# Attention with two-bank exponentials, maxima pieces that share banks, and sums and numerators scattered by DMA into a feature-major result

## The edit

- The exponential reads two banks at once: a step wider than 256 columns is done as two units of two heads, a narrower one as one unit of four heads. A group has 20 units in place of 48 exponentials; there are two slots of two banks.
- A bank of the maxima holds as many heads as fit (four of 128 columns, two of 256). Every maximum, the diagonal ones and the others, is now the same masked reduction with a negative scale and a minimum, which writes the negated maximum straight into `mneg`. A second piece of the same row starts from the first one's result.
- GpSimd splits the negated maxima into three bfloat16 parts; one bfloat16 matmul turns all three, and ScalarE copies them out.
- The values carry 16 columns of ones, so that the sum appears on 16 partitions beside the numerators. ScalarE copies both as before; 16 DMA transfers for each group (two halves, four heads, sums and numerators) scatter them into `rs` and `attn`, which has the features on the partitions. VectorE inverts 512 sums on each partition at a time, twice for every two groups (once for each half), and GpSimd multiplies.
- The feed-forward stage copies the feature-major result once and has no `turn_attn`.

```diff
 ROWS = HD * len(Q_PARTS)
 MROWS = 3
-RING = 4
+RING = 3
...
-def chunks_of_head():
+def units_of_group():
     out = []
-    for qt in range(KT):
+    for s, (_, _, _, w) in enumerate(STEPS):
+        out += [(s, (0, 1)), (s, (2, 3))] if 2 * w > QUAD else [(s, (0, 1, 2, 3))]
+    return out
+def pieces_of_group():
+    out = []
+    def fill(qt, k0, w):
+        heads = QUAD // w
+        for j0 in range(0, GH, heads):
+            out.append([(j, qt, k0, w, (j - j0) * w) for j in range(j0, j0 + heads)])
+    for qt in reversed(range(KT)):
         n = P * (qt + 1)
         for k0 in range(0, n, QUAD):
-            out.append((qt, k0, min(QUAD, n - k0)))
+            fill(qt, k0, min(QUAD, n - k0))
     return out
...
+PIECES = pieces_of_group()
+NPIECE = len(PIECES)
+OPS_TO = [sum(len(p) for p in PIECES[:e]) for e in range(NPIECE + 1)]
+NOPS = OPS_TO[-1]
+EARLY = 10
+BESIDE = [2, 2, 2, 1, 3, 1] + [2] * 8 + [2, 2, 2, 1, 3, 1]
+assert len(BESIDE) == NUNIT and sum(BESIDE) == NPIECE
+SLOT_AT = [sum(BESIDE[(NUNIT - EARLY + i) % NUNIT] for i in range(n)) for n in range(NUNIT + 1)]
+TURN_SLOT = 3
+TURN_AT = SLOT_AT[TURN_SLOT]
+BANKS = 3
+assert (NPIECE + 1) % BANKS == 0
...
                 for u in range(2):
-                    dve.memset(vp[:, u, :, :, HD:HD + 1], 1.0).then_inc(filled, 1)
-                    dve.memset(vp[:, u, :, :, HD + 1:], 0.0).then_inc(filled, 1)
+                    dve.memset(vp[:, u, :, :, HD:], 1.0).then_inc(filled, 1)
...
-        mneg = sb("mneg", [P, GH * KT])
-        mrest = sb("mrest", [GH * KT, P])
-        mT = sb("mT", [GH * KT, MROWS, P], BF16)
...
         wscale = sb("wscale", [P, WB])
         winv = sb("winv", [P, WB])
...
+        def beside(k, u, left):
+            ahead, slot = divmod(u + EARLY, NUNIT)
+            if left <= ahead:
+                return None
+            return k + ahead + 1, slot, range(SLOT_AT[slot], SLOT_AT[slot + 1])
+        def bank(u, j):
+            s, heads = UNITS[u]
+            w, i = STEPS[s][3], j - heads[0]
+            per = max(1, QUAD // w) if len(heads) == GH else 1
+            return ST[:, u % SLOTS, i // per, i % per * w:(i % per + 1) * w]
+        def unit(u):
+            s, heads = UNITS[u]
+            w = STEPS[s][3]
+            if len(heads) < GH:
+                return ST[:, u % SLOTS, :, 0:w]
+            return ST[:, u % SLOTS].rearrange("p a c -> p (a c)")[:, 0:GH * w].rearrange("p (j w) -> p j w", j=GH)
...
+                def scatter(b, k, qc):
+                    sp.wait_ge(o_ready, groups(b, k, 2, qc + 2))
+                    if k % 2 == 0:
+                        sp.wait_ge(norm_done, groups(b, k, 1, qc + 1))
+                    g = k % NG
+                    for j in range(GH):
+                        lo, row = 32 * j, 64 * (g % 2) + HD * j
+                        sp.dma_start(rs[row:row + HD, g // 2, qc * QUAD:(qc + 1) * QUAD], oT[lo + HD:lo + 2 * HD, qc]
+                                     ).then_inc(o_out[qc], 16)
+                        sp.dma_start(turned_quad(attn[row:row + HD], quad(b, k, qc), g // 2), oT[lo:lo + HD, qc]
+                                     ).then_inc(o_out[qc], 16)
+                def group(b, k, left):
+                    if not first(b, k):
+                        scatter(b, k - 1, 1)
+                    if not isinstance(b, int):
+                        sp.wait_ge(pv_done, groups(b, k, NSTEP, RING))
+                        load_packed(sp, env, b, k - 1 + NG)
+                        load_values(b, k - 1 + NG)
+                    scatter(b, k, 0)
+                    if left:
+                        maxima(b, k + 1)
                 load_values(0, 0)
...
-                def piece(b, k, slot, j):
-                    g, i = k % NG, GH * slot + j
-                    ch = ORDER[slot]
-                    qt, k0, w = CHUNKS[ch]
-                    if i == 0:
+                def piece(b, k, e):
+                    g = k % NG
+                    if e == 0:
                         pe.wait_ge(qk_in[g], rounds(b, k, 16 * 2 * len(Q_PARTS)))
-                    pe.wait_ge(piece_max, pieces_before(b, k, i + 1))
-                    pe.matmul(MX[i % BANKS][:, 0:w], qp[g][0:ROWS, j, qt * P:(qt + 1) * P],
-                              kp[g][0:ROWS, j, k0:k0 + w], start=True, stop=True).then_inc(piece_ps, 1)
-                def turn_maxima(b, k):
-                    pe.wait_ge(mneg_ready, groups(b, k, 1, 1))
-                    if not first(b, k):
-                        pe.wait_ge(attn_ready, groups(b, k, 2))
-                    pe.transpose(MISC[0:GH * KT, 0:P], mneg[:], ident[:]).then_inc(mT_ps, 1)
...
+                def turn_maxima(b, k, beside):
+                    pe.wait_ge(parts_ready, groups(b, k, 1, 1))
+                    if beside:
+                        pe.wait_ge(piece_max, groups(b, k + 1, NOPS, OPS_TO[TURN_AT - BANKS + 1]))
+                    pe.matmul(MX[TURN_AT % BANKS][0:MROWS * GH * KT, 0:P], mparts[:].rearrange("p r c -> p (r c)"),
+                              identb[:], start=True, stop=True).then_inc(mT_ps, 1)
+                def scores(b, k, u):
+                    s, heads = UNITS[u]
                     qc, kt, q0, w = STEPS[s]
-                    g, i = k % NG, GH * s + j
-                    if i == 0 and first(b, k):
+                    g = k % NG
+                    if u == 0 and first(b, k):
                         pe.wait_ge(ones, NG)
-                    if i == 0:
+                    if u == 0:
                         pe.wait_ge(m_in[g], rounds(b, k, 16 * MROWS))
-                    pe.wait_ge(exp_done, groups(b, k, EXPS, i + 1))
-                    bank = ST[i % BANKS]
-                    diag = q0 == kt * P
-                    mm = pe.matmul(bank[:, 0:w], kp[g][0:ROWS + MROWS, j, kt * P:(kt + 1) * P],
-                                   qp[g][0:ROWS + MROWS, j, q0:q0 + w], start=True, stop=not diag)
-                    if diag:
-                        mm = pe.matmul(bank[:, 0:P], future[:, QUAD - P:], identb[:], start=False, stop=True)
+                    pe.wait_ge(exp_done, groups(b, k, NUNIT, u + 1))
...
+                    for j in heads:
+                        diag = q0 == kt * P
+                        at = bank(u, j)
+                        mm = pe.matmul(at, kp[g][0:ROWS + MROWS, j, kt * P:(kt + 1) * P],
+                                       qp[g][0:ROWS + MROWS, j, q0:q0 + w], start=True, stop=not diag)
+                        if diag:
+                            mm = pe.matmul(at[:, 0:P], future[:, 2 * QUAD - P:], identb[:], start=False, stop=True)
                     mm.then_inc(st_ps, 1)
...
-                def turn_sums(b, k, qc, last=False):
-                    pe.wait_ge(o_ready, groups(b, k, 2, qc + 2))
-                    pe.wait_ge(attn_ready, groups(b, k, 2, qc + 1))
-                    pe.wait_ge(mT_ready, groups(b, k, 1, qc + (0 if last else 1)))
-                    for t in range(TT):
-                        mm = pe.transpose(MISC[:, t * P:(t + 1) * P], oT[:, qc, t * P:(t + 1) * P], ident[:])
-                    mm.then_inc(oT_ps, 1)
...
+                def take_maxima(b, k):
+                    act.wait_ge(mT_ps, groups(b, k, 1, 1))
+                    if not first(b, k):
+                        act.wait_ge(m_in[(k - 1) % NG], rounds(b, k - 1, 16 * MROWS))
+                    act.activation(mT[:], MX[TURN_AT % BANKS][0:MROWS * GH * KT, 0:P], ACT.Copy).then_inc(mT_ready, 1)
...
-                                act.wait_ge(wy_ready, part(b, k) + 1)
-                                act.activation(wm[:], wy[:], ACT.Abs, scale=C_ROUND).then_inc(wm_ready, 1)
-                act.sem_inc(exp_done, BANKS)
+                    for u, (s, heads) in enumerate(UNITS):
+                        w = STEPS[s][3]
+                        if u == 0 or UNITS_TO[s - 1] == u:
+                            act.wait_ge(pv_done, groups(b, k, NSTEP, s + 1))
+                        act.wait_ge(st_ps, groups(b, k, NUNIT, u + 1))
+                        act.activation(pt[:, s % RING, heads[0]:heads[-1] + 1, 0:w], unit(u), ACT.Exp,
+                                       scale=EXP_SCALE).then_inc(exp_done, 1)
...
+                def split_maxima(b, k):
+                    src = mneg[:, k % 2]
+                    ch = Chain(pool, split_step, groups(b, k, 4))
+                    wait_apart(pool, piece_max, groups(b, k + 1, NOPS), fence)
+                    if not first(b, k):
+                        wait_apart(pool, mT_ps, groups(b, k, 1), fence)
+                    ch.link(pool.tensor_copy(mparts[:, 0], src), fence)
+                    ch.link(pool.tensor_tensor(mrest[:, 0], src, mparts[:, 0], ALU.subtract), fence)
+                    ch.link(pool.tensor_copy(mparts[:, 1], mrest[:, 0]), fence)
+                    ch.link(pool.tensor_tensor(mrest[:, 1], mrest[:, 0], mparts[:, 1], ALU.subtract), fence)
+                    pool.tensor_copy(mparts[:, 2], mrest[:, 1]).then_inc(parts_ready, 1)
```

(180 more changed lines are left out.)

166 lines of the change are left out of this document (58 added, 108 removed).

## The computation

```python
xn = layernorm(x) * ln_g + ln_b
q, k, v = split(xn @ w_qkv.T + b_qkv)            # 16 heads of 16
scores = where(causal, q @ k.T / sqrt(16), -inf)
probs = softmax(scores / 0.1) * clip(sigmoid(xn @ w_ent.T + b_ent), 0.1, 2.0)
x = layernorm(x + 0.1 * ((probs @ v) @ w_out.T + b_out))
# feed-forward on FP4 round trips: silu(x @ w_gate.T) * (x @ w_up.T), then @ w_down.T
x = layernorm(x + ffn(x))
```

## The kernel as it stood

| Quantity | Value |
|---|---|
| Median of 3 runs | 2002.63 us (2002.53 to 2007.43) |
| Span of the profiled execution | 2003.4 us |
| PE busy | 1866.4 us (93%) |
| DVE busy | 1572.9 us (79%) |
| ACT busy | 1047.1 us (52%) |
| POOL busy | 534.6 us (27%) |
| Share of 16 DMA engines, hardware queue | 32.8% |

### One profiled run, no edit

One profiled execution on the slowest core, in us unless ns is written; L12 is line 12 of the kernel. 1 busy time (PEld: TensorE's weight loads), 2 busy tenths in 40 slices (PEclk: granted clock), 3 DMA queues, 4 the chain that ended last, 5 costly groups with the idle time before them and its releaser, 6 DMA issues. The chain is left out here.

```text
span 2003.4 us, 40944 instructions
## 1 busy us (share of the span) xinstructions
PE 1866.4 (93%) x10820; PEld 996.3 (50%) x10820; DVE 1572.9 (79%) x4744; ACT 1047.1 (52%) x2217; POOL 534.6 (27%) x553
## 2 busy tenths in 40 slices
PE   7888779999999999999999999967999999999997
PEld 4455414444444434344344344335777777777765
DVE  7767568887978878788788788527888888888875
ACT  3444406676766667666666667743433433343331
POOL 5666520000000000000000000023555465555543
PEclk9989959999999999999999999989999999999998
DMA  5977792343443525253444432010010001001000
GB/s 166 256 196 206 213 199 44 61 71 64 68 70 62 86 46 86 46 86 61 71 65 66 70 62 44 2 40 11 11 43 21 21 21 42 21 21 42 10 11 32
DMA packets 129326, 140.98 MB, mean 70 GB/s; under 512 B 15840, under 2 KB 99936, under 8 KB 129120
## 3 DMA queue, kind: packets, MB, share of 16 engines
q1 hardware_dynamic: 129120, 138.53, 32.8%
HBM read 87.37 MB, written 50.33 MB: 69 GB/s over the span
## 5 line engine op out<-in xcount | busy, mean ns | idle before, releaser
L797 ACT ACTIVATE pt<-st 128x512 f32<-128x512 f32 (+3 forms) x1536 | 661.5, 494 | 380.9 <-PE st L722 296.4
L852 DVE CUSTOM_DVE_ANT_0 masked<-mx,future 128x384 bf16<-128x384 f32 (+3 forms) x1024 | 467.3, 486 | 113.5 <-PE mx L696 110.4
L719 PE MATMUL st<-qp,kp 99*128 99x512 bf16 (+3 forms) x1536 | 506.3, 336 | 29.2 <-issue 22.9
L696 PE MATMUL mx<-kp,qp 96*128 96x512 bf16 (+3 forms) x1536 | 517.6, 342 | 15.9 <-DVEq L956 9.2
L857 DVE TENSOR_REDUCE mxc<-mx 128x1 f32<-128x512 f32 x512 | 318.5, 682 | 61.1 <-PE mx L696 52.5
L737 PE MATMUL oo<-pt,vg 128*32 128x512 f32 (+3 forms) x3072 | 329.3, 501 | 0.2
L719 PEld LDWEIGHTS st<-qp,kp 99*128 99x128 bf16 x1536 | 150.8, 98 | 283.6 <-ACT pt L797 200.0
L696 PEld LDWEIGHTS mx<-kp,qp 96*128 96x128 bf16 x1536 | 152.3, 99 | 207.4 <-DVE mxc L852 62.8
L722 PE MATMUL st<-identb,future 128*128 128x128 bf16 x1024 | 222.9, 224 | 0.0
L833 POOL TENSOR_TENSOR wy<-wraw,winv 128x160 f32<-128x160 f32 x28 | 12.8, 458 | 743.4 <-DVE winv L923 743.4
L1222 PE MATMUL psum<-wdT,hT 128*128 128x256 f32 (+1 forms) x768 | 190.7, 390 | 0.0
(11 more groups left out here) (119 smaller groups left out, 2228.3 us busy)
## 6 DMA issues: line engine op xcount, KB each, us to landing
qk_parts<-parts SPq DMA_DIRECT2D x128, 192.0 KB, 3.0
qp<-qk_parts SPq DMA_DIRECT2D x192, 128.0 KB, 4.1
kp<-qk_parts SPq DMA_DIRECT2D x192, 128.0 KB, 6.6
v_padded<-vp SPq DMA_DIRECT2D x64, 256.0 KB, 4.0
vg<-v_padded SPq DMA_DIRECT2D x32, 512.0 KB, 8.8
xin<-in_x SPq DMA_DIRECT2D x16, 512.0 KB, 4.3
xres<-in_x SPq DMA_DIRECT2D x16, 512.0 KB, 4.2
out<-x SPq DMA_DIRECT2D x16, 512.0 KB, 3.2
```

The costliest lines, as they stand in the source:

```text
L696: pe.matmul(MX[i % BANKS][:, 0:w], qp[g][0:ROWS, j, qt * P:(qt + 1) * P], kp[g][0:ROWS, j, k0:k0 + w], start=True, stop=True).then_inc(pie ...
L719: mm = pe.matmul(bank[:, 0:w], kp[g][0:ROWS + MROWS, j, kt * P:(kt + 1) * P], qp[g][0:ROWS + MROWS, j, q0:q0 + w], start=True, stop=not diag)
L797: act.activation(pt[:, s % RING, j, 0:w], ST[i % BANKS][:, 0:w], ACT.Exp, scale=EXP_SCALE).then_inc(exp_done, 1)
L852: red = dve.tensor_tensor_reduce(out=masked[:, i % BANKS, 0:w], in0=src, in1=future[:, QUAD - w:], scale=1.0, scalar=MASKED, op0=ALU.add, ...
```

## Measured

Run time went up by 6.4%.

The changed kernel takes 2130.18 us (median of 4 runs, 2121.63 to 2138.46) against 2002.79 us (median of 4 runs of the kernel before): ratio 1.0641, 95% interval 1.0604 to 1.0678.

A forecast was written before the change was run, and what follows sets the result against it. The prediction took VectorE to bind attention at about 95% busy; 2003 - 42 (attention) - 15 (feed-forward) + 5 (end of attention) = 1951 us. It predicted 1950 us, 1905 to 2005 eight times in ten.

The forecast's parts named there:

- The inversion's length: VectorE in attention: inverting 512 elements at 7 ns an element costs an estimated 3.7 us, once a group on average.
- The masked reduction: VectorE's row maxima in attention: nearly the same reduction time as before, 687 against 682 ns.
- VectorE binds at about 95% busy, 30.7 us a group: Attention: VectorE sets the pace, 1.3 us less a group, 42 us over 32 groups.
- The forecast need of 29 us of VectorE a group: Attention: VectorE loses an estimated 2.5 us of its 26.9 us, gains accumulator reads and the inversion, so needs about 29.
- the 32 us that the forecast started from: Attention before the change: two divisions per group ran 25 times in 400 us, so a group takes about 32 us.
- The strongest way to slower: Attention: the 3.7 us inversion blocks maxima, in-order PE stops; 2 us lost a group against 1.3 saved, about 2020 us.
- The DMA scatter itself is off the path: Attention: the scatter's buffers are needed again only a group later, so it adds no time.
- Less PE work, 1.3 us a group in attention and 15 us in feed-forward: Transposes leave PE: about 1.3 us a group in attention, 16.7 us in feed-forward, expected to gain some 15 us there.
- The end of attention: The scatter, inversion and multiplication now standing at the end of attention cost perhaps 5 us.

## Review

### Why the prediction was wrong

**The main cause of the measured outcome.** The change divides by the sums with a VectorE reciprocal of 512 columns, 3.35 us once a group, in the middle of the row maxima. Without that instruction and its wait for the scatter, all else unchanged, the kernel took 1995.4 us against 2130.2 with it; the kernel before with nothing but such a reciprocal added took 2129.1. What makes it dear is above all what it holds up: with the whole instruction moved behind the turning of the maxima and to a point where the scatter has landed, and GpSimd splitting the maxima before it multiplies, the kernel took 2048.5 us, and with the instruction cut into eight slices there 2032.7. So of the 135 us that the inversion costs, about 82 go with its place and GpSimd's order, which were changed together, about 16 more with its being one piece, and about 37 remain; that these are VectorE's added work was not tried (the kernel before lay at 2002.8 to 2006.9 us beside these runs).

**The inversion's length: nearly right.** The estimate was 3.7 us, from the slope between reciprocals of 10 and 16 elements; measured 3.35. The masked reduction was put at the price of the plain one: right for first pieces of a row (683 ns), 748 ns for those that start from an earlier result.

**"VectorE binds at about 95% busy, 30.7 us a group": the step that failed.** Windows over twelve whole groups, the kernel after first, then the kernel without the inversion (start:end, length, busy time and count of PE, PEld, DVE, ACT and POOL, granted clock, DMA share, GB/s):

```profile
464.23:908.28 444.05, 387.62 (x2700) 147.96 (x2700) 351.78 (x1237) 234.31 (x290) 39.56 (x96) 0.92 0.44 73
...
480.50:864.18 383.68, 360.85 (x2700) 143.47 (x2700) 309.21 (x1225) 233.60 (x289) 39.79 (x96) 0.98 0.50 84
```

The forecast need of 29 us of VectorE a group was right: it is 29.3 us (351.78 over 12). But a group took 37.0 us, so VectorE was busy 79% and never came near 95%. The maxima go through an in-order PE with three banks between the two engines, so a stop of VectorE longer than those banks hold becomes a stop of PE and then of ScalarE, and afterwards VectorE waits for them. A busy share averages over this. VectorE's waits for maxima in the kernel before, 500 to 900 us (total, times, longest):

```profile
DVE masked L852 <- PE mx L696: 41.1, 78, 1.0
...
DVE mxc L857 <- PE mx L696: 22.9, 24, 4.5
```

That idle time, 64 us of 400, lay in pieces of about 1 us at most between maxima, but for one of about 4.4 us at each turn of the loop (every fourth group), and a 3.35 us instruction between maxima fits into none of the short ones. Even with the slices at the new places VectorE came only to 340 us of 400. Nor were 30.7 us a group a gain: inside a loop iteration the kernel before already took 30.7 to 31.4 us, and the 32 us that the forecast started from were a mean with the longer group at the loop's turn.

**The strongest way to slower: right mechanism, wrong size.** The prediction named it: the inversion blocks the maxima, three banks hold some 2 us, PE stops; it put the loss at 2 us a group, about 2020 us. Measured are 4.2 us a group over all 32 (134.8 us), and 5.0 in the twelve groups above. There PE idled 2.8 us a group more than without the inversion (56.4 against 22.8 us in all), and was busy 2.2 us a group longer (387.6 against 360.9 us) for as many matmuls, at a granted clock of 0.92 in place of 0.98. The stop itself was thus mis-sized by less than 1 us, and the term left out is TensorE's clock: 360.9 x 0.98 / 0.92 gives 384 us (an estimate), near the 387.6 measured.

Two of these groups show it closely. From 500.1 to 574.2 us (from one copy of the turned maxima by ScalarE to the second next) the kernel took 12.2 us more than the kernel without inversion does for two groups (61.9 us). After the two stops of PE in them the granted clock was 0.50 for 6.4 us and 0.61 for 8.8 us; that is up to 6.6 us (an estimate, 0.50 x 6.4 + 0.39 x 8.8, as if PE alone set the pace there). The next two groups, with the loop's turn among them, lost 8.5 us (74.0 against 65.5 us). The Trainium skill, page "TensorE: Matmul & The Clock Gate", section "Part 1: The HAM clock gate (the "warmup" mystery)", says that the throttled state is the default and that activity releases it. The trace agrees: 0.50 after the stop and 1.00 again later.

**"The DMA scatter itself is off the path": wrong, by little.** Its buffers are indeed free in time, but VectorE waited for its landing ahead of the inversion, 20.4 us in 13 places over 1000 us. With the wait kept and an inversion of only 0.25 us the kernel took 2012.3 us, 17 us more than without both.

**Less PE work, 1.3 us a group in attention and 15 us in feed-forward: not paid back.** Without the inversion, groups inside a loop iteration follow each other every 30.9 us, before every 30.7 to 31.4, though the transposes are gone; only the group across the loop's turn is clearly shorter, 34.5 to 35.9 against 36.5 to 37.0 us. In feed-forward 682 us became 684 us: the transposes left PE, and the stage kept its length. The forecast took PE there as full, 347 us of 350 busy; over the same stretch of 340 us it was busy 328 us before and 325 after. The share of PE counts pipeline latency, as the prediction itself said of attention, and it should have been said of feed-forward too. What sets the 30.9 us and the feed-forward stage's length was not tried.

**The end of attention: 5 us forecast, 9.7 measured,** since scatter, inversion and multiplication stand there one behind the other.

### What to carry to other kernels

Before putting a long instruction into an engine that feeds an in-order queue, compare its length with what the buffers between the two engines hold, not with the engine's idle share; and look at which deadline stands right behind it. Look, too, at what waits for its end: here slices of the inversion made GpSimd's multiplication wait, and the split of the maxima, next in GpSimd's queue, came 4.4 us after the last maximum. If the long instruction can't be avoided, cut it into slices of the length of the engine's usual instructions and put them where the next deadline is farthest. A stop of TensorE of some microseconds should be priced with the slower matmuls that follow it.

### What the runs showed of the hardware

The reciprocal on VectorE costs by the element: 211 ns for 10, 250 for 16, 549 for 64 and 3350 for 512 columns, 6.25 ns for each further column between 16 and 512, while the masked reductions of 512 columns start 0.61 us apart, about 1.2 ns a column. A column of the reciprocal thus costs about five times a reduced one here. The Trainium skill, page "VectorE: DVE Perf Modes", section "First, the fixed hardware budget", says that the reciprocal is an iterative divide with a repeat count of 8. No run here shows that count; what the traces show is the price of a column.

The clock in single places around a stop: after PE stops of 2.8 and 3.2 us it was at a mean of 0.61 and 0.50 of full speed for over 6 us; after one of 1.2 us it stayed at 1.00, and after one of 1.6 us it was at a mean of 0.73 over the next 6.3 us.

VectorE's rounding of a 128x160 block took 1.4 us where it started beside a GpSimd multiplication of 1.27 us (14 places) and 0.32 us in the 14 others. That the one waited for the other was not tried.
